# One loop over both tiles' experts: the near tile's transposes, router and logits in the far part, natural keys in halves

## The chip, the cores and the metric

The kernel runs on the 8 cores of one Trainium2 chip, each with its own half of one batch entry's tokens; no core waits for another. The metric is the device time of the slowest core, in microseconds.

## What is computed

Four layers, each of them a cross-attention and a feed-forward network behind a layer norm. The change lies in layer 0's feed-forward network, a mixture of 8 experts of which each token takes the best two, and in the keys of layer 1's attention:

```python
x = x + _L0_xattn_ref(_layernorm(x), ctx)
x = x + _L0_ffn_ref(_layernorm(x), wg1, bg1, wg2, w_in, w_out)
#   logits = gelu(xn @ wg1 + bg1) @ wg2;  gates of the best two experts, from a softmax
#   y = sum over experts e of gate[e] * (gelu(xn @ w_in[e]) @ w_out[e])
x = x + _L1_xattn_ref(_layernorm(x), ctx, ctx, mask, W_q, W_k, W_v, W_proj, b_proj)   # 16 heads
x = x + _L1_ffn_ref(_layernorm(x), w1, conv_w, conv_b, w2)
...
```

## The kernel before

Each core works on two tiles of tokens: FAR (slot 0; 128 tokens and a halo of 16, 144 columns) and NEAR (slot 1; 256 tokens). The work of each engine is written out by hand, one block for each engine, and the engines meet by semaphores. TensorE writes into two rings of four banks: `act_bank`, emptied by ScalarE, and `dve_bank`, emptied by VectorE. A bank is opened (`open_a`, `open_v`) when the one four places earlier in its ring has been freed; banks are freed in order.

Layer 0's experts run in `l0_ffn` (TensorE: line 499), for FAR and then for NEAR. For a tile: `norm_t` transposes the normed tokens, ScalarE copies them to `XT`; the router (`wg1`) gives `GT`; the logits (`wg2`) go to VectorE, which makes the gates; then for each expert an up-projection (`expert_up`, two matmuls, GELU on ScalarE) one expert ahead, what `beside(e)` puts in, and a down-projection (`expert_down`), which VectorE adds to `X` times the gate (line 1650). The FAR tile's halo rows have their own down-projections, four experts at a time (`halo_down`, after experts 4 and 7); VectorE weighs them (`halo_first_half`, `halo_experts`, lines 1662 and 1668), TensorE sums them (`halo_sum`), and VectorE adds the sum (line 1672). Then comes the FAR tile's next norm (statistics on VectorE, power -0.5 on GpSimd at line 1364, XN on VectorE at line 1577), which layer 1's queries of FAR need; TensorE transposes it in the near part (`queries_norm`, at near expert 1).

VectorE's gates (`l0_gates`, line 1629) are a chain of small operations, each of which waits for the one before (`link`): maximum and subtraction, then the search of the two best experts (`first_best` twice, lines 1622 to 1626, and lines 1636, 1638), then, when GpSimd has raised e to the shifted logits (`gate_exps`, line 1438), the last four (lines 1640 to 1643).

GpSimd, in order: the far gates' exponentials, the masks (lines 1370 to 1372), the natural keys of layer 1 (`keys_natural`, KBN, line 1376, one product for all 16 heads), the FAR norm's power, the near gates' exponentials, the grouped keys (KBM and KBL, lines 1384 and 1386). Layer 1's first scores (`natural_scores`, near experts 4 to 7) wait for KBN and the masks; the halo's scores wait for QHX (VectorE, line 1790).

Around the change, VectorE's order is:

```python
            l0_gates(FAR)
            expert_sums(FAR, 0, 2, beside_l0_far)
            halo_experts()
            layer_norm(FAR)
            l0_gates(NEAR)
            expert_sums(NEAR, 2 * NE, 2, beside_l0_near)
            layer_norm(NEAR)
```

Of the kernel before, what the change touches and what calls it, by code (L numbers as in the profile page):

```python
# [31 lines left out]
F32 = mybir.dt.float32  # L32
# [9 lines left out]
P = 128  # L42
# [85 lines left out]
def build(nc, t, out):  # L128
    ctx = ExitStack()
    with ctx:  # L130
# [225 lines left out]

        def hidden_of(n, n_cols):

            return HTF[:, n, :] if n < 2 * NE else HT[:, n % NHT, 0:n_cols]
# [21 lines left out]
        def _(pe):  # L381
# [16 lines left out]
            def wait_a(*holds):  # L398

                pe.wait_ge(act_free, a_no[holds] + 1)  # L400
# [86 lines left out]
            def halo_sum():  # L487

                pe.wait_ge(halo_gated, 1)
                b = open_v("halo_sum")  # L490
                mm(b[0:HR, 0:D], w["tok32"], halo_part[:, 1, :]).then_inc(dve_filled, 1)
# [7 lines left out]
            def l0_ffn(s, beside):  # L499
                norm_t(1, s)  # L500
                wait_a("XT", 1, s)
                wait_loaded(pe, "l0_0")
                b = open_a("GT", s)
                mm(b[0:32, 0:COLS[s]], w["wg1"], XT[s][:, 0:COLS[s]]).then_inc(act_filled, 1)
                base = s * 2 * NE

                def up(e):
                    for i, (a, _) in enumerate(L0_CHUNKS):
                        if s == 0 and e == a:
                            wait_loaded(pe, f"l0_{i}")  # L510
                    for k in range(2):
                        expert_up(base + 2 * e + k, s, w_in[e][:, k * P:(k + 1) * P])

                up(0)
                if s == NEAR:
                    halo_sum()
                wait_a("GT", s)
                b = open_v("l0_logits", s)
                mm(b[:, 0:NE], GT[s][:, 0:P], w["wg2"])
                mm(b[:, NE:2 * NE], GT[s][:, P:2 * P], w["wg2"]).then_inc(dve_filled, 1)  # L520
                for e in range(NE):
                    if e + 1 < NE:
                        up(e + 1)
                    beside(e)
                    expert_down(base + 2 * e, [w_out[e][:, k * D:(k + 1) * D] for k in range(2)], s)
                    if s == FAR and e in (4, NE - 1):
                        halo_down(e // J - (e == 4))


            def kv_products(a):  # L530
# [36 lines left out]
            def natural_scores(a, s, first, end):  # L567

                if first == 0:
                    wait_a("QTC", a, s)  # L570
                    pe.wait_ge(kbn_ready, a + 1)
                    if a == 0:
                        pe.wait_ge(mask_ready, 1)
                for x in range(first, end):
                    i, c = divmod(x, NCH)
                    k = rows(s)[i]
                    n = min(CH, H - c * CH)
                    b = open_v("natural", a, s, i, c)
# [232 lines left out]


            def beside_l0_far(e):
                if e == 2:
                    weight_sums()
                if e == 3:
                    k_transposes(0)

            def beside_l0_near(e):
                if e == 1:  # L820
                    queries_norm(0, FAR)
                if e == 2:
# [153 lines left out]
            kv_products(0)  # L976
            pe.wait_ge(consts_bf, 1)
            keep_warm(3)
            l0_ffn(FAR, beside_l0_far)
            l0_ffn(NEAR, beside_l0_near)  # L980
            attention1()
            keep_warm(3)
            k_transposes(1)
# [39 lines left out]
        def _(act):  # L1023
# [41 lines left out]
            def l0_ffn(s, beside):  # L1065
                norm_t(1, s)
                b = bank("GT", s)
                if s == 0:
                    wait_loaded(act, "l0_0")
                if s == NEAR:  # L1070
                    act.activation(GT[s][:], b[0:32, 0:2 * P], ACT.Gelu, bias=w["bg1"]).then_inc(act_free, 1)
                else:
                    act.activation(GT[s][:, 0:P], b[0:32, 0:P], ACT.Gelu, bias=w["bg1"])
                    halo = b[0:32, P:P + HR].rearrange("p (o t) -> p o t", o=1).broadcast_to([32, P // HR, HR])
                    act.activation(GT[s][:, P:2 * P].rearrange("p (o t) -> p o t", t=HR), halo, ACT.Gelu, bias=w["bg1"]).then_inc(act_free, 1)
                for k in range(2):
                    hidden(s * 2 * NE + k, COLS[s])
                for e in range(NE):
                    if e + 1 < NE:
                        for k in range(2):  # L1080
                            hidden(s * 2 * NE + 2 * (e + 1) + k, COLS[s])
                    beside(e)

            def weight_sums():

# [224 lines left out]
                l3_relu(1)  # L1310

            def beside_l0_far(e):
                if e == 3:
                    k_transposes(0)

            def beside_l0_near(e):
# [12 lines left out]
            k3_root()  # L1329
            ready(ACT.Gelu)  # L1330
            weight_sums()
            l0_ffn(FAR, beside_l0_far)
            l0_ffn(NEAR, beside_l0_near)
            ready(ACT.Exp)
            attention1()
            ready(ACT.Silu)
# [17 lines left out]
        def _(pool):  # L1354
# [16 lines left out]
                pool.tensor_scalar(MT[:], masks_raw[:, a:b].bitcast(U8), BIG, -BIG, ALU.mult, ALU.add)  # L1371
                pool.tensor_scalar(ML[:], masks_raw[0:CR, b:b + MT_WORDS].bitcast(U8), BIG, -BIG, ALU.mult, ALU.add).then_inc(mask_ready, 1)

            def keys_natural(a):
                pool.wait_ge(act_free, a_no["KTC", a] + 1)
                pool.tensor_tensor(KBN[a][:], KTC[a][:].bitcast(F32).rearrange("p (o c) -> p o c", o=1).broadcast_to([P, H, C]),
                                   w["ind16"].rearrange("p (h o) -> p h o", o=1).broadcast_to([P, H, C]), ALU.mult).then_inc(kbn_ready, 1)

            def keys_grouped(a, first=0, end=G):
                if first == 0:  # L1380
# [129 lines left out]
        def _(dve):  # L1510
# [117 lines left out]
            def l0_gates(s):  # L1628
                L, M = lg[s], gm[s]
                b = bank("l0_logits", s)  # L1630
                free(cp(L[:, 0], b[:, 0:2 * NE].rearrange("p (t e) -> p t e", e=NE)))
                freed()
                link(red(M[:, 0, :], L[:, 0], AX, ALU.max))
                tt(L[:, 5], L[:, 0], over(M[:, 0, :], NE), ALU.subtract).then_inc(l0_shifted, 1)
                first_best(L, M, 0, 1)
                link(stt(L[:, 2], L[:, 1], -3.0e38, L[:, 0], ALU.mult, ALU.add))
                first_best(L, M, 2, 3)
                link(tt(L[:, 3], L[:, 3], L[:, 1], ALU.add))
                dve.wait_ge(l0_exps, s + 1)
# [629 lines left out]
```

## Time and profile before

| | us |
|---|---|
| timed runs | 174.9 and 176.2, median 175.55 |
| profiled execution, its own time | 173.68 |
| its span, first to last instruction, of the slowest core | 171.9 |
| spans of the 8 cores | 169.0 to 171.9 |
| TensorE busy | 161.6 (94%) |
| VectorE busy | 123.8 (72%) |
| ScalarE busy | 89.6 (52%) |
| GpSimd busy | 60.0 (35%) |

The profile is of one execution, and its rows are those of the slowest core (core 4). PE is TensorE, DVE is VectorE, ACT is ScalarE, POOL is GpSimd. The experts of layer 0 run from 19.4 to 55.6 us of the span, the far ones until 33.2. What lies between the span and the execution's own time is 1.8 us.

### The profile page before, as it was taken

The numbers are of one execution on the slowest core, as the hardware profiler recorded it, in microseconds if no ns is written. First come the engines' busy times: TensorE is split into PE (matmuls) and PEld (weight loads), VectorE is DVE, ScalarE is ACT, GpSimd is POOL, SyncE is SP. The second block draws the span as 40 slices with busy tenths as digits, with TensorE's granted clock in tenths as the row PEclk, the third lists the DMA queues.
The fourth block names the chain that finished last, engine by engine and source line by source line (L and its number), as shares of the span: only waits on it lengthen the run. The fifth ranks groups of instructions, "written<-read, shape, count | busy, mean of one in ns | idle before, by whom it ended". The sixth has DMA issues, their size and how long they took to land.

```text
span 171.9 us, 3786 instructions; the slowest of 8 cores (169.0 to 171.9 us)
## 1 busy us (share of the span) xinstructions
PE 161.6 (94%) x1332; PEld 130.7 (76%) x1332; DVE 123.8 (72%) x465; ACT 89.6 (52%) x242; POOL 60.0 (35%) x105
## 2 busy tenths in 40 slices
PE   6699999899899999999999999999999898999994
PEld 6576697778688775556668899979988796776993
DVE  6637787437987796978656996769568799845782
ACT  2056844344315463037636676639136774777581
POOL 8600359518940599012001000220425624401340
PEclk9969999999999999999999999999999999999999
DMA  5899980000000000000000000000000000000001
GB/s 71 259 307 341 363 249 33 0 4 0 0 0 4 2 0 0 4 0 0 4 0 0 4 2 0 19 0 17 0 0 4 0 2 0 4 0 4 0 4 31
DMA packets 2962, 7.43 MB, mean 43 GB/s; under 512 B 368, under 2 KB 1664, under 8 KB 2816
## 3 DMA queue, kind: packets, MB, share of 16 engines
q1 hardware_dynamic: 2768, 7.12, 13.7%
q8 instruction: 11, 0.18, 0.4%
q10 hardware_dynamic: 176, 0.07, 0.2%
q14 instruction: 7, 0.06, 0.1%
HBM read 6.93 MB, written 0.13 MB: 41 GB/s over the span
## 4 chain that ended last, share of the span: by engine, by line
PE 72%; DVE 11%; ACT 5%; POOL 4%; issue 3%; DMA 2%; POOLq 1%; SPq 0%; DVEq 0%
PE act_bank L406 36%; PE dve_bank L406 25%; PE act_bank L410 7%; PE dve_bank L410 3%; DMA X<-in_x 2%; DVE CV L1880 2%; POOL lg L1438 2%; POOL rstd L1364 1%; DVE stats L1556 1%; DVE XN L1577 1%; DVE X L1650 1%; DVE mv L1561 1%; ACT XT L1038 1%; ACT QS L1038 1%; POOL pack_l L1417 1%
## 5 line engine op out<-in xcount | busy, mean ns | idle before, releaser
L406 PE MATMUL act_bank<-ones_row 128*128 128x128 f32 x304 | 41.5, 286 | 1.4 <-POOL mv L1453 1.4
L1364 POOL TENSOR_TENSOR rstd<-mv,mhalf 128x1 f32<-128x1 f32 (+2 forms) x21 | 13.2, 630 | 79.7 <-DVE mv L1561 79.7
L406 PEld LDWEIGHTS act_bank<-ones_row 128*128 128x128 f32 x304 | 38.6, 201 | 1.8 <-POOL mv L1453 1.4
L406 PE MATMUL act_bank<-XT,pack_l 128*128 128x144 f32 (+4 forms) x92 | 19.1, 330 | 1.2 <-ACT XT L1038 1.2
L1062 ACT ACTIVATE probs_or_hidden<-act_bank 128x144 f32<-128x144 f32 (+1 forms) x32 | 10.3, 336 | 15.0 <-PE act_bank L406 14.6
L1125 ACT ACTIVATE probs_or_hidden<-act_bank 128x512 f32<-128x512 f32 (+4 forms) x36 | 15.0, 473 | 5.8 <-PE act_bank L406 5.7
L1784 DVE TENSOR_REDUCE QN<-dve_bank 128x3 f32<-128x462 f32 (+1 forms) x30 | 15.6, 574 | 1.9 <-PE dve_bank L406 1.8
L1650 DVE SCALAR_TENSOR_TENSOR X<-dve_bank,GATE,X 128x128 f32<-128x128 f32 x40 | 13.2, 346 | 3.7 <-PE dve_bank L406 2.9
L406 PEld LDWEIGHTS act_bank<-XT,pack_l 128*128 128x128 f32 (+1 forms) x92 | 13.2, 187 | 3.4 <-ACT XT L1038 1.8
L406 PE MATMUL dve_bank<-pack_l,probs_or_hidden 128*128 128x128 f32 (+1 forms) x128 | 14.9, 280 | 0.2 <-ACT KS L1038 0.2
L406 PEld LDWEIGHTS dve_bank<-pack_l,probs_or_hidden 128*128 128x128 f32 (+1 forms) x128 | 13.1, 171 | 0.9 <-issue 0.5
L406 PE MATMUL act_bank<-QS,KBM 128*128 128x128 f32 (+2 forms) x64 | 13.2, 313 | 0.4 <-ACT QS L1038 0.2
L1038 ACT ACTIVATE XT<-act_bank 128x128 f32<-128x128 f32 (+2 forms) x14 | 4.2, 302 | 17.5 <-PE act_bank L410 17.3
L406 PEld LDWEIGHTS act_bank<-QS,KBM 128*128 128x128 f32 x64 | 10.6, 197 | 1.7 <-ACT QS L1038 0.8
L406 PE MATMUL dve_bank<-KBN,QTC 128*128 128x462 f32 (+1 forms) x30 | 11.3, 450 | 0.1
L1577 DVE TENSOR_SCALAR XN<-X,mv,rstd 128x128 f32<-128x128 f32 (+1 forms) x24 | 7.5, 339 | 5.4 <-POOL rstd L1364 5.2
L1384 POOL TENSOR_TENSOR KBM<-KS,pack_consts 128x512 fp32r<-128x512 f32 x8 | 8.3, 1040 | 5.4 <-DVE GATE L2012 4.5
L1806 DVE RECIPROCAL r<-dve_bank 128x4 f32<-128x4 f32 (+2 forms) x20 | 3.2, 178 | 8.4 <-PE dve_bank L410 7.9
L1038 ACT ACTIVATE UT<-act_bank 128x128 f32<-128x128 f32 (+2 forms) x16 | 4.9, 307 | 6.5 <-PE act_bank L406 6.4
L406 PE MATMUL act_bank<-probs_or_hidden,VA 128*32 128x128 f32 (+2 forms) x128 | 7.8, 315 | 0.2 <-ACT probs_or_hidden L1125 0.2
L1106 ACT ACT_TABLE_LOAD x6 | 7.7, 1283 | 0.1
L410 PE MATMUL act_bank<-pack_ident,XN 128*128 128x128 f32 (+1 forms) x20 | 5.2, 298 | 2.5 <-DVE XN L1577 2.2
(303 smaller groups left out, 350.3 us busy)
## 6 DMA issues: line engine op xcount, KB each, us to landing
pack_l<-in_l SPq DMA_DIRECT2D x2, 768.0 KB, 11.8
pack_l2f<-in_l2f SPq DMA_DIRECT2D x1, 1024.0 KB, 17.9
pack_l<-in_l SPq DMA_DIRECT2D x1, 648.0 KB, 14.4
pack_l<-in_l SPq DMA_DIRECT2D x1, 640.0 KB, 18.7
pack_l<-in_l SPq DMA_DIRECT2D x1, 532.5 KB, 8.6
pack_l1f<-in_l1f SPq DMA_DIRECT2D x1, 512.0 KB, 7.5
rows<-in_rows SPq DMA_DIRECT2D x1, 460.0 KB, 12.9
pack_l<-in_l SPq DMA_DIRECT2D x1, 392.0 KB, 9.1
```

What stands on the lines that cost most here:

```text
L406: return pe.matmul(o, lhs, rhs, start=start, stop=stop, **k)
L410: return pe.matmul(o, i, (ident if id_ is None else id_)[0:k, 0:k], start=True, stop=True, is_transpose=True)
L1038: act.activation(dst, src(b), ACT.Copy).then_inc(act_free, 1)
L1062: ins = act.activation(o, i, ACT.Gelu) if bias is None else act.activation(o, i, ACT.Gelu, bias=bias)
L1106: act.activation(spare[:, n_ready[0]:n_ready[0] + 1], spare[:, 0:1], func)
L1125: act.activation(PT[g % 2][:, j0 * n:j0 * n + m], b[:, 0:m], ACT.Exp).then_inc(act_free, 1)
L1364: pool.tensor_tensor(rstd[:, n, 0:k], mv[:, n, 0:k, 1], mhalf[:, 0:k], ALU.pow).then_inc(norm_rstd, 1)
L1384: pool.tensor_tensor(KBM[a][:, g], KS[:, g, 0:P].rearrange("p (o c) -> p o c", o=1).broadcast_to([P, J, P]), o1.broadcast_to([P, J, P]), A ...
L1438: pool.tensor_tensor(lg[s][:, 6].rearrange("p t e -> p (t e)"), euler[:], lg[s][:, 5].rearrange("p t e -> p (t e)"), ALU.pow).then_inc(l0_ ...
L1577: last = ts(XN[s][0:k, i, :], X[s][0:k, i, :], mean(n, i, k), rstd[0:k, n, i:i + 1], ALU.subtract, ALU.mult)
L1650: last = stt(X[s][0:k, i, :], b[0:k, i * D:(i + 1) * D], GATE[s][0:k, i, e:e + 1], X[s][0:k, i, :], ALU.mult, ALU.add)
L1784: free(red(QN[s][0:k, i, c * CH:c * CH + n, 3 * E8], b[0:k, 0:n * C].rearrange("p (h c) -> p h c", c=C), AX, ALU.max, negate=True))
```

## The change

`l0_ffn` becomes one loop over 16 experts, the far tile's 8 and then the near tile's, so that the first near up-projection stands ahead of the last far down-projection. The near tile's transposes stand beside far expert 1, its router beside expert 2, its logits beside expert 3, and these go into a bank of ScalarE, which copies them to SBUF for VectorE. The sum of the halo stands beside near expert 0. Two warming matmuls are added behind the far transposes. VectorE's gates are cut in three: the near tile's maximum and subtraction stand ahead of the end of the far gates, its search of the best two ahead of the addition of far expert 4, its last four operations ahead of that of far expert 6. GpSimd takes the near exponentials right behind the far ones, then the first half of the natural keys, the FAR norm's power, the second half, and the masks. The index in `hidden_of` names the same places as before.

```diff
             def l0_ffn(beside):
+                def up(n):
+                    s, e = divmod(n, NE)
 ...
+                norm_t(1, FAR)
+                keep_warm(2)
+                wait_loaded(pe, "l0_0")
+                router(FAR)
                 up(0)
 ...
+                logits(FAR)
+                for n in range(2 * NE):
+                    s, e = divmod(n, NE)
+                    if n + 1 < 2 * NE:
+                        up(n + 1)
+                    beside(n)
+                    expert_down(2 * n, [w_out[e][:, k * D:(k + 1) * D] for k in range(2)], s)
+                    if n in (4, NE - 1):
+                        halo_down(n // J - (n == 4))
 ...
-                    pe.wait_ge(kbn_ready, a + 1)
+                    pe.wait_ge(kbn_ready, (2, 3)[a])
 ...
             def beside_l0_far(e):
+                if e == 1:
+                    norm_t(1, NEAR)
                 if e == 2:
+                    router(NEAR)
+                if e == 3:
+                    logits(NEAR)
                     weight_sums()
-                if e == 3:
                     k_transposes(0)
 
             def beside_l0_near(e):
+                if e == 0:
+                    halo_sum()
 ...
+            def logits_near():
+                drain(("l0_logits", NEAR), lg[NEAR][:, 0].rearrange("p t e -> p (t e)"), first(2 * NE))
 ...
-            def keys_natural(a):
+            def keys_natural(a, first, end):
 ...
             gate_exps(FAR)
+            gate_exps(NEAR)
+            keys_natural(0, 0, H // 2)
+            power()
+            keys_natural(0, H // 2, H)
             masks()
-            keys_natural(0)
-            power()
-            gate_exps(NEAR)
             keys_grouped(0)
 ...
             def beside_l0_far(e):
                 if e == 1:
                     halo_gate_columns()
-                if e == 2:
+                if e == 3:
                     weight_means()
+                if e == 4:
+                    l0_gates_mid(NEAR)
                 if e == 5:
                     halo_first_half()
+                if e == 6:
+                    l0_gates_end(NEAR)
 ...
-            l0_gates(FAR)
+            l0_gates_start(FAR)
+            l0_gates_mid(FAR)
+            l0_gates_start(NEAR)
+            l0_gates_end(FAR)
             expert_sums(FAR, 0, 2, beside_l0_far)
             halo_experts()
             layer_norm(FAR)
-            l0_gates(NEAR)
             expert_sums(NEAR, 2 * NE, 2, beside_l0_near)
```

VectorE before, from the FAR tile's second norm on (XN0 is the normed FAR tile; lg1 and gm1 are the near tile's logits and maxima, dve_bank1 the bank that TensorE left them in):

```order
L1577 TENSOR_SCALAR XN0<-X0,mv,rstd 128x128
L1577 TENSOR_SCALAR XN0<-X0,mv,rstd 16x128
L1631 COPY lg1<-dve_bank1 128x16
L1633 TENSOR_REDUCE gm1<-lg1 128x2
L1634 TENSOR_TENSOR lg1<-lg1,gm1 128x16
L1622 TENSOR_REDUCE gm1<-lg1 128x2
L1623 TENSOR_TENSOR lg1<-lg1,gm1 128x16
```

All of the near gates stood behind that norm. VectorE in the change, from the addition of far expert 3 (dve_bank1 holds its down-projection) on:

```order
L1681 SCALAR_TENSOR_TENSOR X0<-dve_bank1,GATE0,X0 128x128
L1644 TENSOR_REDUCE gm1<-lg1 128x2
L1645 TENSOR_TENSOR lg1<-lg1,gm1 128x16
L1646 TENSOR_TENSOR lg1<-lg1,pack_consts 128x16
L1647 TENSOR_REDUCE gm1<-lg1 128x2
L1648 TENSOR_TENSOR lg1<-lg1,gm1 128x16
```

and, seven operations on, from the end of the search on (dve_bank2 holds down-projection 4, dve_bank3 the halo's first half, dve_bank0 down-projection 5):

```order
L1666 TENSOR_TENSOR lg1<-lg1 128x16
L1681 SCALAR_TENSOR_TENSOR X0<-dve_bank2,GATE0,X0 128x128
L1693 TENSOR_SCALAR XR0<-dve_bank3,halo_gate 128x128
L1681 SCALAR_TENSOR_TENSOR X0<-dve_bank0,GATE0,X0 128x128
L1671 TENSOR_REDUCE gm1<-lg1 128x2
```

The search now stands between the far additions of experts 3 and 4, and the end of the gates behind that of expert 5.

TensorE before, from far down-projection 6 on (two matmuls into dve_bank1; 7 into dve_bank2, the halo's second half into dve_bank3; XN1 and XT1 are the near tile's):

```order
L406 MATMUL dve_bank1<-pack_l0_2,probs_or_hidden 128x128 x2
L406 MATMUL dve_bank2<-pack_l0_2,probs_or_hidden 128x128 x2
L406 MATMUL dve_bank3<-pack_l0_1,probs_or_hidden 32x128
L406 MATMUL dve_bank3<-pack_l0_2,probs_or_hidden 32x128 x3
L406 MATMUL dve_bank3<-pack_l0_1,probs_or_hidden 32x128
L406 MATMUL dve_bank3<-pack_l0_2,probs_or_hidden 32x128 x3
L410 MATMUL act_bank1<-pack_ident,XN1 128x128 x2
L406 MATMUL act_bank2<-XT1,pack_l0_0 32x256
L406 MATMUL act_bank3<-XT1,pack_l0_0 128x256
```

TensorE in the change, from the same down-projection on:

```order
L406 MATMUL dve_bank1<-pack_l0_2,probs_or_hidden 128x128 x2
L406 MATMUL act_bank0<-XT1,pack_l0_0 128x256
L406 MATMUL act_bank1<-XT1,pack_l0_0 128x256
L406 MATMUL dve_bank2<-pack_l0_2,probs_or_hidden 128x128 x2
L406 MATMUL dve_bank3<-pack_l0_1,probs_or_hidden 32x128
```

The first near up-projection stands ahead of far down-projection 7, and no transposes, router or logits stand behind it. Down-projection 7 takes dve_bank2, the bank of down-projection 4.

## Rows read from the trace of the kernel before

**Rows 1.** The page: TensorE's busy time, and its granted clock in 40 slices.
```profile
PE 161.6 (94%) x1332; PEld 130.7 (76%) x1332; DVE 123.8 (72%) x465; ACT 89.6 (52%) x242; POOL 60.0 (35%) x105
...
PEclk9969999999999999999999999999999999999999
```

**Rows 2.** Chain that ended last: start us, us, what, from 36 to 47 us.
```profile
36.15 0.29 DVE X L1672
...
39.22 2.91 POOL lg L1438
...
46.58 0.79 DVE QHX L1790
```

**Rows 3.** Busy us (instructions) of PE, PEld, DVE, ACT, POOL, then clock, DMA.
```profile
47.41:57.40 9.99, 9.99 (x67) 8.04 (x67) 7.65 (x23) 3.36 (x7) 2.15 (x8) 1.00 0.01 2
```

**Rows 4.** Timeline of TensorE: start us, us, what, count [idle before <-releaser].
```profile
25.46 0.44 PE L410 MATMUL act_bank<-pack_ident,KH 128*128 128x128 f32 x2
...
27.79 0.68 PE L406 MATMUL dve_bank<-pack_l,probs_or_hidden 128*128 128x128 f32 x4 [0.17 <-ACT KS L1038]
...
28.80 1.18 PE L406 MATMUL dve_bank<-pack_l,probs_or_hidden 128*128 128x128 f32 x20
...
33.20 0.44 PE L410 MATMUL act_bank<-pack_ident,XN 128*128 128x128 f32 x2
34.11 1.68 PE L406 MATMUL act_bank<-XT,pack_l 128*32 128x256 f32 x6 [0.47 <-ACT XT L1038]
35.72 0.39 PE L406 MATMUL dve_bank<-XR,pack_consts 128*16 128x128 f32 x2
36.04 0.61 PE L406 MATMUL dve_bank<-pack_l,GT 32*128 32x8 f32 x4
36.58 1.13 PE L406 MATMUL act_bank<-XT,pack_l 128*128 128x256 f32 x4
37.55 1.05 PE L406 MATMUL dve_bank<-pack_l,probs_or_hidden 128*128 128x128 f32 x8
...
39.30 0.43 PE L410 MATMUL act_bank<-pack_ident,XN 128*128 128x128 f32 x2
...
47.41 0.34 PE L406 MATMUL dve_bank<-KTC,QHX 128*128 128x154 f32 x1 [0.72 <-DVE QHX L1790]
```

**Rows 5.** Timeline of GpSimd, 26 to 47 us.
```profile
26.32 0.70 POOL L1370 TENSOR_SCALAR MN<-masks_raw 128x616 bf16<-128x616 uint8 x1
...
28.30 4.30 POOL L1376 TENSOR_TENSOR KBN<-KTC,pack_consts 128x2464 fp32r<-128x2464 f32 x1
...
39.22 2.90 POOL L1438 TENSOR_TENSOR lg<-euler,lg 128x16 f32<-128x16 f32 x1 [1.20 <-DVE lg L1634]
42.09 1.04 POOL L1384 TENSOR_TENSOR KBM<-KS,pack_consts 128x512 fp32r<-128x512 f32 x1
43.09 0.36 POOL L1386 TENSOR_TENSOR KBL<-KS,pack_consts 128x104 fp32r<-128x104 f32 x1
...
46.03 1.04 POOL L1384 TENSOR_TENSOR KBM<-KS,pack_consts 128x512 fp32r<-128x512 f32 x1
```

**Rows 6.** Timeline of VectorE, 28 to 47 us.
```profile
28.73 1.13 DVE L1650 SCALAR_TENSOR_TENSOR X<-dve_bank,GATE,X 128x128 f32<-128x128 f32 x3
...
38.05 0.59 DVE L1577 TENSOR_SCALAR XN<-X,mv,rstd 128x128 f32<-128x128 f32 x2 [0.81 <-POOL rstd L1364]
...
39.06 0.16 DVE L1622 TENSOR_REDUCE gm<-lg 128x2 f32<-128x16 f32 x1
...
41.37 0.17 DVE L1638 TENSOR_TENSOR lg<-lg 128x16 f32<-128x16 f32 x1
...
42.51 0.65 DVE L1642 TENSOR_TENSOR lg<-lg 128x16 f32<-128x16 f32 x1
43.19 0.28 DVE L1643 TENSOR_TENSOR GATE<-lg,gm 128x16 f32<-128x16 f32 x1
...
46.58 0.78 DVE L1790 TENSOR_TENSOR QHX<-QTC,pack_consts 128x256 fp32r<-128x256 f32 x1
```

More of the change, by code:

```diff
@@ L357, in hidden_of @@
         def hidden_of(n, n_cols):
-            return HTF[:, n, :] if n < 2 * NE else HT[:, n % NHT, 0:n_cols]
+            return HTF[:, n, :] if n < 2 * NE else HT[:, (n - 2 * NE) % NHT, 0:n_cols]
         a_no, v_no = {}, {}
@@ L497, in weight_sums, with router, logits @@
                 mm(b[:, 0:2], ones_row[:], wsum[:, 0:2]).then_inc(dve_filled, 1)
-            def l0_ffn(s, beside):
-                norm_t(1, s)
+            def router(s):
                 wait_a("XT", 1, s)
-                wait_loaded(pe, "l0_0")
                 b = open_a("GT", s)
                 mm(b[0:32, 0:COLS[s]], w["wg1"], XT[s][:, 0:COLS[s]]).then_inc(act_filled, 1)
-                base = s * 2 * NE
-                def up(e):
+            def logits(s):
+                wait_a("GT", s)
+                b = (open_v if s == FAR else open_a)("l0_logits", s)
+                mm(b[:, 0:NE], GT[s][:, 0:P], w["wg2"])
+                mm(b[:, NE:2 * NE], GT[s][:, P:2 * P], w["wg2"]).then_inc(dve_filled if s == FAR else act_filled, 1)
@@ L508, in up, with l0_ffn @@
+            def l0_ffn(beside):
+                def up(n):
+                    s, e = divmod(n, NE)
                     for i, (a, _) in enumerate(L0_CHUNKS):
-                        if s == 0 and e == a:
+                        if n == a:
                             wait_loaded(pe, f"l0_{i}")
                     for k in range(2):
-                        expert_up(base + 2 * e + k, s, w_in[e][:, k * P:(k + 1) * P])
-                up(0)
-                if s == NEAR:
-                    halo_sum()
@@ L517, in l0_ffn @@
[L517 to L527, printed above, removed]
+                        expert_up(2 * n + k, s, w_in[e][:, k * P:(k + 1) * P])
@@ L978, in _ @@
             keep_warm(3)
-            l0_ffn(FAR, beside_l0_far)
-            l0_ffn(NEAR, beside_l0_near)
+            l0_ffn(lambda n: beside_l0_far(n) if n < NE else beside_l0_near(n - NE))
             attention1()
@@ L1063, in hidden, with router @@
                 ins.then_inc(act_free, 1)
-            def l0_ffn(s, beside):
-                norm_t(1, s)
+            def router(s):
                 b = bank("GT", s)
-                if s == 0:
-                    wait_loaded(act, "l0_0")
                 if s == NEAR:
@@ L1075, in l0_ffn @@
                     act.activation(GT[s][:, P:2 * P].rearrange("p (o t) -> p o t", t=HR), halo, ACT.Gelu, bias=w["bg1"]).then_inc(act_free, 1)
+            def logits_near():
+                drain(("l0_logits", NEAR), lg[NEAR][:, 0].rearrange("p t e -> p (t e)"), first(2 * NE))
+            def l0_ffn(beside):
+                norm_t(1, FAR)
+                wait_loaded(act, "l0_0")
+                router(FAR)
                 for k in range(2):
-                    hidden(s * 2 * NE + k, COLS[s])
-                for e in range(NE):
-                    if e + 1 < NE:
+                    hidden(k, COLS[FAR])
+                for n in range(2 * NE):
+                    if n + 1 < 2 * NE:
                         for k in range(2):
-                            hidden(s * 2 * NE + 2 * (e + 1) + k, COLS[s])
-                    beside(e)
+                            hidden(2 * (n + 1) + k, COLS[(n + 1) // NE])
+                    beside(n)
             def weight_sums():
@@ L1312, in beside_l0_far @@
             def beside_l0_far(e):
+                if e == 1:
+                    norm_t(1, NEAR)
+                if e == 2:
+                    router(NEAR)
                 if e == 3:
+                    logits_near()
                     k_transposes(0)
@@ L1331, in _ @@
             weight_sums()
-            l0_ffn(FAR, beside_l0_far)
-            l0_ffn(NEAR, beside_l0_near)
+            l0_ffn(lambda n: beside_l0_far(n) if n < NE else beside_l0_near(n - NE))
             ready(ACT.Exp)
@@ L1372, in masks @@
                 pool.tensor_scalar(ML[:], masks_raw[0:CR, b:b + MT_WORDS].bitcast(U8), BIG, -BIG, ALU.mult, ALU.add).then_inc(mask_ready, 1)
-            def keys_natural(a):
+            def keys_natural(a, first, end):
                 pool.wait_ge(act_free, a_no["KTC", a] + 1)
-                pool.tensor_tensor(KBN[a][:], KTC[a][:].bitcast(F32).rearrange("p (o c) -> p o c", o=1).broadcast_to([P, H, C]),
-                                   w["ind16"].rearrange("p (h o) -> p h o", o=1).broadcast_to([P, H, C]), ALU.mult).then_inc(kbn_ready, 1)
+                n = end - first
+                pool.tensor_tensor(KBN[a][:, first:end], KTC[a][:].bitcast(F32).rearrange("p (o c) -> p o c", o=1).broadcast_to([P, n, C]),
+                                   w["ind16"][:, first:end].rearrange("p (h o) -> p h o", o=1).broadcast_to([P, n, C]), ALU.mult).then_inc(kbn_ready, 1)
             def keys_grouped(a, first=0, end=G):
@@ L1626, in first_best, with l0_gates_start, l0_gates_mid @@
                 link(tt(L[:, k], L[:, k], over(M[:, 7, :], NE), ALU.is_equal))
-            def l0_gates(s):
+            def l0_gates_start(s):
                 L, M = lg[s], gm[s]
-                b = bank("l0_logits", s)
-                free(cp(L[:, 0], b[:, 0:2 * NE].rearrange("p (t e) -> p t e", e=NE)))
-                freed()
+                if s == FAR:
+                    b = bank("l0_logits", s)
+                    free(cp(L[:, 0], b[:, 0:2 * NE].rearrange("p (t e) -> p t e", e=NE)))
+                    freed()
+                else:
+                    dve.wait_ge(act_free, a_no["l0_logits", s] + 1)
                 link(red(M[:, 0, :], L[:, 0], AX, ALU.max))
                 tt(L[:, 5], L[:, 0], over(M[:, 0, :], NE), ALU.subtract).then_inc(l0_shifted, 1)
+            def l0_gates_mid(s):
+                L, M = lg[s], gm[s]
                 first_best(L, M, 0, 1)
@@ L1638, in l0_gates, with l0_gates_end @@
                 link(tt(L[:, 3], L[:, 3], L[:, 1], ALU.add))
+            def l0_gates_end(s):
+                L, M = lg[s], gm[s]
                 dve.wait_ge(l0_exps, s + 1)
```

## The prediction

> **What bounds the kernel now.** I read the page first: TensorE is busy for 161.6 of 171.9 us and its granted clock is at the full level (2.4 GHz) in all but one of the forty slices [rows 1]. So the end moves if work on TensorE goes, or if its waits go or come. The stretch that the change touches is layer 0's experts, from 19.4 to 55.6 us. The chain of waits says that this stretch is not TensorE alone: it leaves TensorE at 36.15 us for the far tile's last addition and its norm, spends 2.91 us in GpSimd's power for the near gates, goes on through VectorE's gates, additions and QHX, and comes back to TensorE at 47.41 [rows 2, 4]. From there to 57.4 TensorE is busy 9.99 of 9.99 us [rows 3]: whatever is won or lost by 47.41 is handed on whole.
>
> TensorE's waits in that stretch are few [rows 4]: 0.17 us ahead of down-projection 3 (put down to ACT, but that one had long been done; the bank comes free when VectorE has added down-projection 0), 0.47 at the seam for the copy of the near tile's transposes, 0.72 for QHX. Together 1.36 us: the most that the change can win here.
>
> **The change on TensorE.** Nothing is removed but waits; two warming matmuls are added where TensorE waits for ScalarE's copy of the far transposes (a wait of the kind that is 0.47 us at the seam), and cost nothing while that wait covers them; if it did not, two small matmuls, 0.2 us. Moved from the seam into the far part: two transposes (0.44 us), the near router (34.11 to 35.72 is router and first up-projection, 1.61; an up-projection alone is 36.58 to 37.55, 0.97; so 0.64) and the near logits (36.04 to 36.58, 0.54) [rows 4]. That is 1.62; as the ends of matmuls overlap I take 1.5 us, which is in the program either way. Without waits, TensorE would come to the far tile's second norm transposes at 39.30 - 0.17 - 0.47 = 38.65 us, 0.65 earlier than now.
>
> **The change on VectorE and GpSimd.** Here I walk the new order, in the time of the trace before.
> 1. The keys' transposes took 25.46 to 27.62 and down 3 follows them; with 1.5 us put ahead, down 3 starts at 27.79 - 0.17 + 1.5 = 29.1. The near logits end some 2.3 us ahead of it, at 26.8. ScalarE's copy and the hand-over take 0.4 (the 0.47 at the seam is such a pair): 27.2.
> 2. VectorE's near maximum and subtraction, 0.4 us: 27.6. They stand ahead of the end of the far gates, whose four operations (0.17 each, with hand-overs 0.7) now end at 28.3. Only then can the far additions start, but TensorE asks for the first freed bank at 29.1 only: no cost there, and the 0.17 is gone.
> 3. GpSimd's near power, 2.90 us [rows 5], runs from 27.7 to 30.6. Then comes the first half of the natural keys: 4.30 / 2 = 2.15 us [rows 5], from 30.6 to 32.75.
> 4. VectorE adds down 0, the halo gates, down 1, down 2, the weight means and down 3 (0.38 an addition [rows 6], 0.4 and 0.3 for the others) until 30.5. Then stand the twelve linked operations that pick the near tile's two best experts, 39.06 to 41.54 = 2.48 us [rows 6].
>
> Steps 3 and 4 meet. In the rows before, the gates' product that starts at 42.51 takes 0.65 us, and ends at 43.16, 0.03 after GpSimd's KBM (42.09 to 43.13); the next, 0.28, ends 0.03 after KBL; QHX at 46.58 takes 0.78 and runs past KBM's end at 47.07 [rows 5, 6]. The same forms take 0.17 elsewhere in the gates. So a product with both inputs in SBUF waits for the end of the GpSimd product that runs. The Trainium skill says so too (SBUF — State Buffer, "Who interferes with whom"): such a VectorE instruction shares a read interface with GpSimd, held for a whole instruction; the rows agree, and by it step 4's term is the full wait. While the power runs, gates go at their 0.2 us pace (39.06 to 41.54), so the power holds nobody. Additions of expert outputs, which read a bank, kept 0.38 under KBN (28.73). No row has the best-two search under KBN. Its cost lies between 0 and 2.15 us. I take 2.0, as KBN is a product like KBM: the second of the twelve wants to start at 30.75 and ends at 32.8, the search at 34.9 instead of 33.0.
>
> 5. What is queued behind: the addition of down 4 (35.3), halo first half (35.65), down 5 (36.05), the end of the near gates (0.7, GpSimd idle: 36.7), down 6 and 7 (37.5), the halo's second half (37.9). TensorE's down 7 needs the bank of down 4. Before it started about 33.2 - 1.2 = 32.0 (one down and one halo are 1.18 together, at 28.80 [rows 4]); with 1.3 for the shift of down 3 and 0.97 for the up-projection now ahead of it, TensorE is there at 34.25 and waits until 35.4: 1.15 us. The halo sum then waits for 37.9 plus 0.15: 0.4 us more.
> 6. From the start of the halo sum to XN it was 35.72 to 38.65, 2.93 us [rows 4, 6]; now 38.05 to 41.0. Before, logits, two up-projections and a down lay beside it; the logits and one up are gone from there (1.5 us), and TensorE waits for about 0.9 us. The far transposes start at 41.05: 1.75 us later than at 39.30.
> 7. After that the gates are long ready, VectorE is no longer behind, and QHX (at 46 to 47) is there before TensorE wants it at 48.4: the 0.72 goes. The second half of the keys and the masks (2.15, and 26.32 to 28.30 for the three mask operations [rows 5], after the norm's power at 40.3) are ready at 44.5 and needed at 47.6: nothing.
>
> Sum: 1.15 + 0.4 + 0.9 - 0.17 - 0.47 - 0.72 = +1.1 by waits, 1.75 - 0.72 = +1.0 by the walk. I take +1.0 us, and nothing later that takes it back, as TensorE is full from there. The profiled execution's own time is 173.68 (span 171.9 and 1.8 around it): 174.7. The timed runs are 174.9 and 176.2, median 175.55; the mean of all three is 174.9, which I take as base: 175.9 us.
>
> **The rivals.**
> - *The search is not held up* (VectorE's reads get in between GpSimd's). Then step 4 ends at 33.0, TensorE meets no bank that isn't free, the halo sum starts when TensorE gets there (36.45), XN is at 39.4: +0.1 at the transposes, and with the 0.72 it is -0.6: 174.3. For it speaks that all rows of VectorE under KBN kept their length; against it that none of these reads SBUF twice.
> - *The second half is worse than the first* (slower). The norm's power releases both XN and, as GpSimd's next, the second half. If XN's two operations wait for it, 2.15 us come on top of step 6, TensorE stands idle all that time: +3.2, 178.1; it decides as soon as XN's operations, too, wait for a GpSimd product that runs. XN before ran beside nothing (38.05) [rows 6], so no row excludes it. Against it: XN's operations read one tensor each, and the additions, with one besides the bank, kept 0.38 under KBN (28.73). The Trainium skill (same section) counts tensor_scalar among the operations that can take both interfaces in their fast modes; by that the time would be this rival's. XN's two operations take 0.59 us [rows 6], as much for each as an addition that reads a bank, so I give it little.
> - *All waits go* and the norm's latency is covered: -1.36, 173.6. Against it: step 6 needs 2.93 us of cover and finds under 2.1.
>
> **How the numbers follow.** 0.68 for the forecast, 0.17 for the first rival, 0.09 for the second, 0.06 for the third. The forecast's own range, from a search held for 1.6 to 2.15 us and runs that scatter by 0.7, is 175.0 to 177.0. The range that leaves out 2 in 10 reaches to the rivals: 173.9 to 177.9. About 2% (3.5 us) is what a measurement of this kernel can tell from no change. The waits that could go are 1.36 us in all, so faster by that much gets 0.01; slower needs the second rival and more, 0.05; the rest 0.94.
>
> **What would show it.** Right, if in the changed kernel's trace one of the early products of the near gates is about 2 us long and ends with the first KBN half, TensorE waits some 1 us before the last far down-projection and again before the halo sum and the second far transposes, and not for QHX. Wrong, if these operations keep 0.2 us, if XN is long, or if TensorE runs through the seam without waiting.

## The result, and the profile after

The changed kernel is slower: the ratio of its time to that of the kernel before is 1.0324 [1.0252, 1.0395], three timed executions of 178.2 to 178.6 us against five of 171.8 to 173.6. (The comparison leaves out executions in which the cores of one die ran longer at a lower clock, down to a mean of 0.82, and those over 1.5% above the fastest of their kernel.) The forecast was 175.9 us, which is +1.0; measured are +5.6.

The profiled execution took 180.11 us, its span 178.3 on core 6. The spans of the 8 cores are 172.4 to 178.3 us, their mean clocks 1.00 to 0.96; before they were 169.0 to 171.9 and 0.99 to 1.00. The page of after, TensorE's busy time and clock, beside [rows 1]:

```profile
PE 165.0 (93%) x1336; PEld 133.3 (75%) x1336; DVE 127.1 (71%) x464; ACT 89.9 (50%) x243; POOL 60.2 (34%) x106
...
PEclk9858999999699999999999999999999999999999
```

Four matmuls more, yet 3.4 us more busy time: part of the matmuls ran at half clock. Besides the 8, 5 and 8 at the start there is a 6 in the eleventh slice, 44.6 to 49.0 us. The chain of after that ended last, start, us and what, beside [rows 2]:

```profile
32.24 2.23 DVE lg L1645
...
41.25 0.71 POOL rstd L1384
...
41.99 3.05 DVE XN L1599 x2
...
45.08 0.49 PE act_bank L410 x2
45.57 2.00 PE dve_bank L406 x8
47.57 1.60 PE act_bank L406 x4
...
51.05 0.87 PE act_bank L406 x4
```

GpSimd's power for the near gates is gone from it. Two VectorE lines are new: one product of the search with 2.23 us and the FAR tile's second XN with 3.05, which was 0.59 [rows 6]. The up-projection behind the transposes takes 1.60 us, a later one 0.87. GpSimd of after, beside [rows 5], columns as there:

```profile
29.33 2.90 POOL L1459 TENSOR_TENSOR lg<-euler,lg 128x16 f32<-128x16 f32 x1 [1.70 <-DVE lg L1659]
32.19 2.25 POOL L1397 TENSOR_TENSOR KBN<-KTC,pack_consts 128x1232 fp32r<-128x1232 f32 x1
41.25 0.70 POOL L1384 TENSOR_TENSOR rstd<-mv,mhalf 128x2 f32<-128x2 f32 x1 [6.82 <-DVE mv L1583]
41.92 2.24 POOL L1397 TENSOR_TENSOR KBN<-KTC,pack_consts 128x1232 fp32r<-128x1232 f32 x1
44.25 0.71 POOL L1390 TENSOR_SCALAR MN<-masks_raw 128x616 bf16<-128x616 uint8 x1
```

VectorE of after, beside [rows 6]:

```profile
32.04 0.17 DVE L1644 TENSOR_REDUCE gm<-lg 128x2 f32<-128x16 f32 x1
32.24 2.22 DVE L1645 TENSOR_TENSOR lg<-lg,gm 128x16 f32<-128x16 f32 x1
34.50 0.18 DVE L1646 TENSOR_TENSOR lg<-lg,pack_consts 128x16 f32<-128x16 f32 x1
...
35.54 0.17 DVE L1645 TENSOR_TENSOR lg<-lg,gm 128x16 f32<-128x16 f32 x1
...
41.99 3.04 DVE L1599 TENSOR_SCALAR XN<-X,mv,rstd 128x128 f32<-128x128 f32 x2 [0.81 <-POOL rstd L1384]
...
51.73 0.48 DVE L1821 TENSOR_TENSOR QHX<-QTC,pack_consts 128x256 fp32r<-128x256 f32 x1
```

Read the two side by side. The search's product starts at 32.24, with GpSimd's first half of KBN, and ends at 34.46, when that half ends (32.19 + 2.25 = 34.44); the same line takes 0.17 at 35.54, when GpSimd has nothing to do. XN starts at 41.99, 0.07 after the second half. Its two operations, taken singly, are 2.26 and 0.86 us: the first ends within 0.1 us of the second half (44.16), the second within 0.1 of the first mask (44.25 + 0.71). TensorE of after, beside [rows 4]:

```profile
37.08 1.26 PE L406 MATMUL dve_bank<-pack_l,probs_or_hidden 128*128 128x128 f32 x20 [1.08 <-DVE X L1681]
...
39.66 0.39 PE L406 MATMUL dve_bank<-XR,pack_consts 128*16 128x128 f32 x2 [0.27 <-DVEq L1701]
...
45.08 0.49 PE L410 MATMUL act_bank<-pack_ident,XN 128*128 128x128 f32 x2 [3.08 <-DVE XN L1599]
...
53.77 0.40 PE L406 MATMUL dve_bank<-KTC,QHX 128*128 128x154 f32 x1
```

The wait for QHX (0.72) is gone; 1.08, 0.27 and 3.08 have come. The stretches around the longest wait, columns as in [rows 3] (the clock stands third from the end):

```profile
38.00:45.00 7.00, 3.74 (x31) 2.42 (x22) 5.44 (x14) 1.54 (x4) 3.61 (x3) 1.00 0.00 0
45.00:49.00 4.00, 3.92 (x14) 3.49 (x15) 1.14 (x5) 0.68 (x2) 3.84 (x7) 0.57 0.00 0
49.00:52.00 3.00, 3.00 (x22) 2.55 (x21) 1.83 (x7) 1.10 (x4) 3.00 (x6) 1.00 0.00 0
```

The granted clock is full while TensorE waits and falls to the half level (1.2 GHz) from 45.5 to 48.9, just when it has work again. Seven of the 8 cores fall to the half level for 3.4 or 6.8 us, and the fall begins between 1 us ahead of the end of that wait and 1 us behind it; core 0 does not fall. Five of the 8 also fall for 3.4 us at 26 to 32 us, in the far part, where none did in the profile before.

To separate waits from clock I measure, on a core that keeps the full clock, from the first product of the search on the far tile's gates (line 1623 before, 1645 after) to the first QS copy of layer 1: 33.68 us before, 37.06 after (core 0 of each). This is the full-clock distance below. So the waits cost 3.4 us, and what is left of 5.6, some 2 us, is clock. The traces agree: on cores 4 and 6, which fell for 3.4 us behind the wait, the same stretch is 1.64 us longer than on core 0, and 2.7 to 2.8 on cores 2, 3 and 7, which fell for 6.8. The falls in the far part cost nothing here: on cores 1, 2, 3 and 7 the transposes come as long after the far gates as on core 0, as the lost time lies in the waits of 1.08 and 0.27.

### The profile page after: what moved, and what is told of

The parts are those of the page before. It is cut to its first block, busy times and chain, and to the rows that moved or that the text cites. A ratio compares the mean times of both kernels' runs of the same rounds, so it can differ in the third digit from the quotient of the medians.

```text
span 178.3 us, 3794 instructions; the slowest of 8 cores (172.4 to 178.3 us)
## 1 busy us (share of the span) xinstructions
PE 165.0 (93%) x1336; PEld 133.3 (75%) x1336; DVE 127.1 (71%) x464; ACT 89.9 (50%) x243; POOL 60.2 (34%) x106
## 4 chain that ended last, share of the span: by engine, by line
PE 71%; DVE 16%; ACT 5%; DMA 2%; issue 2%; POOL 2%; POOLq 0%; SPq 0%; DVEq 0%; ACTq 0%
PE act_bank L406 36%; PE dve_bank L406 25%; PE act_bank L410 7%; PE dve_bank L410 3%; DVE XN L1599 3%; DMA X<-in_x 2%; DVE X L1681 2%; DVE CV L1911 2%; POOL rstd L1384 1%; DVE lg L1645 1%; DVE stats L1578 1%; DVE mv L1583 1%; ACT QS L1049 1%; POOL pack_l L1438 1%; POOLq L130 0%
## 5 line engine op out<-in xcount | busy, mean ns | idle before, releaser
L406 PE MATMUL act_bank<-ones_row 128*128 128x128 f32 x308 | 42.3, 287 | 1.4 <-POOL mv L1474 1.4
L406 PEld LDWEIGHTS act_bank<-ones_row 128*128 128x128 f32 x308 | 39.1, 201 | 1.8 <-POOL mv L1474 1.4
L406 PE MATMUL act_bank<-XT,pack_l 128*128 128x144 f32 (+4 forms) x92 | 19.8, 339 | 0.4 <-ACT XT L1049 0.4
L406 PE MATMUL dve_bank<-pack_l,probs_or_hidden 128*128 128x128 f32 (+1 forms) x128 | 15.9, 290 | 1.1 <-DVE X L1681 1.1
L406 PEld LDWEIGHTS dve_bank<-pack_l,probs_or_hidden 128*128 128x128 f32 (+1 forms) x128 | 13.9, 179 | 2.4 <-ACT probs_or_hidden L1073 2.1
L406 PEld LDWEIGHTS act_bank<-XT,pack_l 128*128 128x128 f32 (+1 forms) x92 | 13.8, 193 | 2.4 <-issue 0.6
L1599 DVE TENSOR_SCALAR XN<-X,mv,rstd 128x128 f32<-128x128 f32 (+1 forms) x24 | 9.9, 441 | 5.4 <-POOL rstd L1384 5.2
L410 PEld LDWEIGHTS act_bank<-pack_ident,XN 128*128 128x128 f32 (+1 forms) x20 | 2.9, 151 | 7.7 <-DVE XN L1599 4.8
```

What stands on the lines that cost most here:

```text
L406: return pe.matmul(o, lhs, rhs, start=start, stop=stop, **k)
L410: return pe.matmul(o, i, (ident if id_ is None else id_)[0:k, 0:k], start=True, stop=True, is_transpose=True)
L1599: last = ts(XN[s][0:k, i, :], X[s][0:k, i, :], mean(n, i, k), rstd[0:k, n, i:i + 1], ALU.subtract, ALU.mult)
```

## The experiments

Four theories. **A**: XN waits for GpSimd's second half, and TensorE's idle 3 us is followed by the half clock. **B**: VectorE is late by what the change put into the far part. **C**: the half clock behind the transposes has nothing to do with that wait. **D**: the half clock in the far part follows TensorE's thin matmuls that now stand together (near logits, sum columns, key transposes).

**XN first.** GpSimd takes the second half only when XN is written:

```diff
             power()
+            pool.wait_ge(xn_ready[FAR], xn_no(2, FAR))
             keys_natural(0, H // 2, H)
```

> The change, but GpSimd waits for XN of the far tile's second norm before it takes the second half of the natural keys. Theory A (XN waits for the second half, TensorE stands idle for 3 us, its clock falls for one or more windows): XN's two operations take 0.35 us each, TensorE's wait ahead of the far transposes falls from 3.1 to about 0.9 us, no slice at half clock, and the time is about 1 us above the kernel before (ratio 1.000 to 1.012). Theory B (the far part is late by VectorE's added work, and the clock falls by itself in this kernel): XN is short, but the ratio stays above 1.02 and the half-clock stretches stay. The first half still lies beside the search: one of its products takes 2.2 us by both.

Measured: 1.0071 [1.0036, 1.0105]. VectorE of its core 0, then TensorE:

```profile
37.80 0.59 DVE L1600 TENSOR_SCALAR XN<-X,mv,rstd 128x128 f32<-128x128 f32 x2 [0.81 <-POOL rstd L1384]
```

```profile
38.44 0.49 PE L410 MATMUL act_bank<-pack_ident,XN 128*128 128x128 f32 x2 [0.63 <-DVE XN L1600]
```

XN is 0.59 again (GpSimd's second half now starts behind it, at 38.47), TensorE waits 0.63, no core falls behind the transposes (three fall in the far part), and the full-clock distance is 34.62 us: 2.44 us of the 3.38 were this hold. B falls as the main cause: VectorE had the same work. What is left of it is the search, which is still held (2.22).

**TensorE kept busy while it waits.** 26 warming matmuls ahead of the far transposes, and 13 in a second kernel, the holds as in the change:

```diff
                 if e == 1:
+                    keep_warm(13)
                     queries_norm(0, FAR)
```

> The change, with 26 warming matmuls (0.11 us each, 2.9 us) ahead of the far transposes in the near part, where TensorE waits for XN. Theory A: XN still takes 2.26 and 0.86 us, and the transposes start as late as in the change, but the granted clock stays full; the time is 2 to 3 us above the kernel before (ratio 1.010 to 1.020), as on the one core of the change that kept its clock. Theory C (the idle time doesn't set the clock): half-clock stretches stay, ratio 1.03.

> The change with 13 warming matmuls ahead of the far transposes in the near part (0.22 us each by the run with 26, so 2.8 us in a wait of 3.07). Theory A: XN still takes 2.26 and 0.86 us, the transposes start no later than in the change, counted from the far gates, but no half-clock stretch follows them; ratio 1.012 to 1.020, less than the change's 1.032. Theory C (idle time doesn't set the clock): half-clock stretches follow as in the change, ratio 1.03.

With 26: 1.0355 [1.0315, 1.0394]. I mis-sized it: a warming matmul is 0.22 us (two records), so 26 are 5.7 us against a wait of 3.07, and the transposes came 2.6 us later. With 13: 1.0132 [1.0022, 1.0242]. Its core 6, TensorE and then the stretch behind the transposes:

```profile
37.92 3.06 PE L406 MATMUL act_bank<-ones_row 128*128 128x128 f32 x26
41.16 0.49 PE L410 MATMUL act_bank<-pack_ident,XN 128*128 128x128 f32 x2 [0.18 <-DVE XN L1600]
```

```profile
41.00:45.00 4.00, 3.84 (x26) 3.26 (x27) 1.94 (x9) 1.35 (x4) 3.79 (x8) 1.00 0.00 0
```

XN is held as long as in the change, the distance at full clock is the same (37.07 us), and none of the 8 cores falls behind the transposes. C falls: the wait, not the transposes, brings the half clock. By the two ratios (1.0324 / 1.0132) the clock is worth 1.9%, some 3 us; their intervals together leave 1 to 5.5, which holds the 1.6 to 2.8 of the traces.

**Another cut.** The keys in 14 and 2 heads instead of 8 and 8:

```diff
-            keys_natural(0, 0, H // 2)
+            keys_natural(0, 0, 14)
             power()
-            keys_natural(0, H // 2, H)
+            keys_natural(0, 14, H)
```

> The change with the natural keys cut into 14 and 2 heads. Theory A (a VectorE operation that reads SBUF twice, or copies in SBUF, waits for the GpSimd product that runs): the long product of the search takes about 3.7 to 3.9 us, XN's first operation 0.5 to 0.7, its second as long as the first mask operation holds it, up to 0.9; TensorE's idle time moves from ahead of the far transposes (3.07 to about 1) to ahead of the last far down-projection (1.08 to about 2.6).

VectorE of its profile, then GpSimd:

```profile
31.18 3.26 DVE L1645 TENSOR_TENSOR lg<-lg,gm 128x16 f32<-128x16 f32 x1
...
41.96 1.49 DVE L1599 TENSOR_SCALAR XN<-X,mv,rstd 128x128 f32<-128x128 f32 x2 [0.81 <-POOL rstd L1384]
```

```profile
30.62 3.79 POOL L1397 TENSOR_TENSOR KBN<-KTC,pack_consts 128x2156 fp32r<-128x2156 f32 x1
...
41.90 0.70 POOL L1397 TENSOR_TENSOR KBN<-KTC,pack_consts 128x308 fp32r<-128x308 f32 x1
```

One execution, 176.85 us. Both holds follow the length of GpSimd's piece: the search's product ends with the larger one (30.62 + 3.79 = 34.41, 31.18 + 3.26 = 34.44), XN's first operation is 0.72. TensorE's wait for XN falls to 1.53 on this core, where about 1 was expected. On five cores the wait ahead of down-projection 7 is now 2.63 us, and four of these fall behind it, at 35.5 to 35.9.

**The first half out of the way**, alone and with XN first: GpSimd waits for a semaphore that VectorE sets at the end of the near gates.

```diff
+            pool.wait_ge(near_gated, 1)
             keys_natural(0, 0, H // 2)
```

> The change, but GpSimd takes the first half of the natural keys after the near gates are done; the second half still stands right behind the norm's power. Theory A: the search's products take 0.17 to 0.22 us, XN still takes 2.26 and 0.86; the far transposes start about 1.6 us earlier than in the change, counted from the far gates, and TensorE waits for XN about as long as in the change; ratio 1.01 to 1.03, depending on the clock. If the ratio falls under 1.005, the first hold was the costly one and theory A is wrong about the second.

> The change, but GpSimd takes the first half of the natural keys after the near gates are done and the second half after XN of the far tile's second norm. Theory A: no product of the search over 0.25 us, XN 0.35 us, TensorE's waits ahead of the last far down-projection and the halo sum go, some 0.9 us stay ahead of the far transposes, 0.7 ahead of the halo's scores is gone; 0.6 us below the kernel before (ratio 0.993 to 1.003). Theory B: no gain over the change from this, ratio above 1.02.

Alone, it has no time that can be compared; its profile has the search's product at 0.18 us, XN still at 2.26 and 0.86, and the far transposes 1.65 us earlier, counted from the far gates, than in the change (cores 2 and 3). The wait for XN is 3.07 us, as in the change, and all 8 cores fall to half clock within 1.1 us of its end. With both, each XN operation is at most 0.35, only the 0.63 us wait is left, and the full-clock distance is 32.96 us: 1.66 less than with XN first and 0.72 less than before. Yet the ratio was 1.0073 [1.0037, 1.0110], outside what I expected. Cores 0, 1, 4 and 6 had the half clock at 27 to 33 us, which cost them 1.5 to 2.1 us (34.5 and more in place of 32.96), and the slowest core counts. With XN first such a fall cost nothing: its cores 3, 5 and 7 fell there too and have the same distance as the others. The waits of 1.08 and 0.27 took it in, and these went with the search's hold.

**What comes of the far part's clock.** Two attempts on both halves cleared: the key transposes beside far expert 5, and three warming matmuls ahead of them.

> Both halves clear of VectorE as before (first half behind the near gates, second behind XN), and the transposes of the keys stand beside far expert 5, no longer right behind the near router, logits and weight sums. Theory D (the stretch at half clock between 26 and 33 us, on half of the cores, comes from the thin matmuls that now stand together there): no core falls there; ratio 0.993 to 1.002. Otherwise (the stretch has another cause): half of the cores fall as before, ratio 1.007.

> Both halves clear of VectorE, and three full warming matmuls (0.65 us) ahead of the transposes of the keys. Theory D: fewer cores fall between 26 and 33 us, and the time is at the kernel before's (ratio 0.997 to 1.005). Otherwise: as many fall, and the ratio is 1.007 plus 0.004.

The first was 1.0203 [1.0152, 1.0255]: without the key transposes TensorE waits 1.48 us ahead of down-projection 3, whose bank VectorE frees only when the near logits are in, and 7 of 8 cores fall. That tests the wait, not D. The second was 0.9988 [0.9908, 1.0068], with 3 of 8 cores falling: no answer. So the next kernels set the thin matmuls apart and cleared that wait as well:

```diff
                 if e == 2:
                     router(NEAR)
+                    k_transposes(0)
                 if e == 3:
                     logits(NEAR)
                     weight_sums()
-                    k_transposes(0)
 ...
-            l0_gates_start(NEAR)
             l0_gates_end(FAR)
 ...
                 if e == 3:
+                    l0_gates_start(NEAR)
                     weight_means()
```

and two of them also take FAR's second transposes and its queries one near expert later (beside 2 and 3), to cover the 0.63 us.

> Both halves of the natural keys out of VectorE's way, as in the kernel where only the clock of the far part was left (ratio 1.0073), and the thin matmuls of TensorE set apart: the transposes of layer 1's keys stand beside far expert 2, the near logits beside expert 3, with an up- and a down-projection between them; VectorE takes the near maximum and subtraction ahead of the addition of far expert 3, so that the far additions no longer wait for the near logits. Theory D (thin matmuls that stand together are what the half clock at 26 to 33 us follows): none of the 8 cores falls there, TensorE has no wait above 0.3 us in the far part, a core at full clock goes from the far gates to the first QS in 33.0 us (before 33.7), and the ratio is 0.996 (0.992 to 1.000). Rival (what stands beside the key transposes is not what sets it): 3 to 5 of 8 cores fall as before, ratio 1.003 to 1.010.

> Both halves out of the way, thin matmuls together as in the change, and layer 1's far transposes and queries one near expert later (beside near experts 2 and 3), so that the 0.63 us wait ahead of the transposes has another up- and down-projection (1.7 us) beside it. Waits: none ahead of the transposes; QHX may be late by 0 to 0.5 us. On a core at full clock, far gates to first QS 32.4 us (32.96 with the wait). Theory D: cores still fall at 26 to 33 us, 3 to 5 of 8, and the ratio is 1.003 (0.998 to 1.008). If fewer than 2 fall, D loses its control.

> Both edits: thin matmuls apart, far transposes and queries one near expert later. Theory D: no core falls in the far part, no wait ahead of the transposes, 32.4 us from the far gates to the first QS on a full-clock core, ratio 0.992 (0.988 to 0.997), faster than both kernels. Rival: 3 to 5 cores fall and the ratio is 1.000 to 1.006.

On this chip all three came out below the kernel before, each by less than the 2% that the prediction named as what can be told apart: 0.9826 [0.9740, 0.9913] apart, 0.9855 [0.9762, 0.9949] later, 0.9860 [0.9778, 0.9941] both. The distances at full clock are as expected or better: 32.96, 32.12 and 32.12 us. D was not decided: 2, 2 and 1 of 8 cores fell, and the kernel before lost its clock often there too. A stretch of 3.4 us at half clock lowers a core's mean clock by 0.01 (3.4 x 0.5 / 170), so the stretches of an execution can be counted, all 8 cores together, where no core's mean clock is under 0.9: 5.0 for the kernel before on this chip (7 executions, standard error 1.4), 2.2 and 3.2 on the two chips of the earlier runs (18 each, 0.4 and 0.5). The 1.5 in the next expectation counts only the executions that a ratio is made of. Two kernels ran again side by side:

> The same kernel as the one with thin matmuls apart and the far transposes one near expert later, on whichever chip comes, with more rounds and beside the kernel with only both halves out of the way. On a core that keeps the full clock 32.1 us from the far gates to the first QS (before 33.7), which is 1.6 us or 0.9% of the time: the ratio is 0.990 (0.982 to 0.997) whatever the chip if theory D holds, since then half clock stretches are no more frequent than in the kernel before (cores with clock below 0.995 in the timed runs, counted for both). Rival: the earlier 0.986 was that chip, on which the kernel before also lost its clock often (5 stretches an execution against 1.5 on the others); then on a chip where before loses it rarely this kernel loses it 4 to 8 times and the ratio is 0.998 to 1.006.

> Both halves out of the way and nothing else, beside the same runs of before: on one chip 1.0073. Theory D: 5 to 9 half clock stretches an execution, more than the kernel with thin matmuls apart on the same chip, ratio 1.003 to 1.010. Rival (the chip sets it): as many stretches as that kernel, and a ratio 0.5% above it, which is what the 0.84 us between their waits is worth.

Measured: 0.9956 [0.9917, 0.9995] for thin matmuls apart and transposes later, 1.0067 [1.0024, 1.0109] for both halves cleared alone. Stretches an execution: 3.5 before (22 executions), 5.3 apart and later (11), 8.3 cleared alone (12; the standard errors are 0.3 to 0.5). In the profiles 1 core of 8 falls at 26 to 32 us with them apart, 6 of 8 with them together. The same six microseconds of core 6, first together, then apart:

```profile
26.00:32.00 6.00, 6.00 (x42) 4.84 (x42) 4.74 (x26) 1.81 (x6) 2.90 (x1) 0.72 0.03 14
```

```profile
26.00:32.00 6.00, 6.00 (x58) 5.56 (x58) 4.50 (x24) 2.62 (x11) 2.90 (x1) 1.00 0.06 21
```

TensorE is busy for 6.00 of 6.00 us in both (the work in them is not the same, so the 42 and 58 matmuls do not compare). Over the profiles of all kernels but two (the one without a comparable time and the one with the 1.48 us wait) 33 of 72 cores of changed kernels fell at 26 to 33 us with the thin matmuls together, and 4 of 24 with them apart; on the two chips that ran both, 8 of 16 and 4 of 24. So D holds on this chip in its direction, and the timed counts agree with it. It is not the whole cause: 5.3 is above 3.5, single stretches at 8 to 19 us are in every kernel, and which core falls differs from execution to execution. What remains of it was not separated.

The waits of that kernel are gone as well; TensorE of its core 6, at the second transposes and the halo's scores:

```profile
37.75 0.43 PE L410 MATMUL act_bank<-pack_ident,XN 128*128 128x128 f32 x2
...
42.97 0.40 PE L406 MATMUL dve_bank<-KTC,QHX 128*128 128x154 f32 x1
```

## Why the prediction was wrong

- **Steps 1 to 4 held**, apart from one bound. The near logits reach VectorE ahead of the end of the far gates, down-projection 3 does not wait, the power holds nobody (0.17 us operations at 29.36 to 31.8), and the second of the search's twelve operations is held by the first half: 2.22 us where the forecast took 2.0 of 0 to 2.15. The bound was passed because the half itself takes 2.25, not 4.30 / 2.
- **Step 5 held.** Waits of 1.08 and 0.27 us were forecast as 1.15 and 0.4.
- **Step 6 failed**, and it is the step that made the prediction wrong. It put 2.93 us from the halo sum to XN and 0.9 of waiting, with XN at its old 0.59. XN took 3.04 and TensorE waited 3.08. With XN's hold taken away the step is right: 0.63 where 0.9 was said. The hold was in the prediction as the second rival, "The second half is worse than the first", priced at +3.2 and given 0.09. The waits measured +3.4 us. What I got wrong is the ground on which it was put aside: "XN's operations read one tensor each", like the additions that kept 0.38 under KBN. An addition reads a bank and one tensor of SBUF; XN reads and writes SBUF alone, and takes its mean and power from SBUF too. No row had XN itself beside a GpSimd product, but the trace of the kernel before has rows that bear on it, and the prediction did not look at them. First VectorE, then GpSimd:

```profile
22.02 0.21 DVE L1688 COPY KN<-KH 128x128 f32<-128x128 f32 x1
...
30.12 0.35 DVE L1662 TENSOR_SCALAR XR<-dve_bank,halo_gate 128x128 f32<-128x128 f32 x1 [0.26 <-PE dve_bank L406]
...
62.41 0.62 DVE L1689 COPY KNL<-KH 26x128 f32<-26x128 f32 x1
62.54 0.55 DVE L1688 COPY KN<-KH 128x128 f32<-128x128 f32 x1
```

```profile
60.90 3.97 POOL L1428 TENSOR_SCALAR pack_l1f<-pack_l1f 128x512 f32<-128x512 f32 x2
```

An operation of XN's kind and size that reads a bank kept 0.35 under KBN. Copies from SBUF to SBUF, with one input, took 0.55 to 0.62 beside GpSimd and 0.21 beside nothing (one, at 62.27, kept 0.21 there too). So the rows speak for a source in SBUF as the difference, and against the prediction's ground; no run varied it by itself. Equal durations of XN and of an addition, each alone, say nothing of what happens beside GpSimd. The Trainium skill (SBUF — State Buffer, "Who interferes with whom") lists tensor_scalar among those that can take both interfaces in their fast modes, and the rows agree that XN is held: 0.35 us alone, 2.26 beside the product.

- **The mask** that follows the second half held XN's other operation for 0.86 us, 0.5 more than alone. Rival two did not have this, nor any step.
- **The clock was in no sum.** The prediction counted an idle TensorE by its length. After 3.08 us of it 7 of 8 cores worked at half clock for 3.4 or 6.8 us: 1.6 to 2.8 us of time by the traces, about 3 by the kernel that filled the wait. That is why the time went past rival two's, which was priced at +3.2 us where +5.6 were measured.
- **Step 7 held.** QHX, the masks and the keys are in time, the 0.72 is gone. Without XN's hold the sum comes out as forecast: +0.94 us at full clock (34.62 - 33.68) for +1.0. The bill for the waits of the change: XN's hold +2.44, the search's +1.66, the rest -0.72 (0.17, 0.47 and 0.72 gone, 0.63 new), together +3.38.
- **The first rival** (the search not held, -0.6) was wrong as a forecast, but its price was near: -0.72 for -0.6 with both holds cleared. The third rival (all waits go, -1.36) needed both holds cleared and one more edit: with the transposes one near expert later as well it is -1.56.

## What to carry to other kernels

When a long GpSimd product is cut and put behind a small operation that also releases VectorE, list what VectorE starts in each piece's time: an operation of 0.35 us that reads SBUF alone took the length of the piece here, and one wait on GpSimd, for VectorE's short operation, gave back 2.44 us here, and no new wait came of it. Price a wait of TensorE of some 3 us at more than its length, and look at the clock of all cores behind it; where the wait can't go, filling it may help: throw-away matmuls gave back about 1.9% here, twice as many gave nothing back (1.0355). And compare waits on cores that kept their clock: on the slowest core, half clock stretches hide gains of 1 us. A wait can hide them too: when it goes, they begin to cost.

## What was not expected of the hardware

- A VectorE operation with one tensor and two columns of SBUF as inputs (128x128, float32) took 0.35 us alone, 2.26 beside a GpSimd product of 2.24 and 0.72 beside one of 0.70; the same on 16 rows took 0.33 alone and 0.86 beside a GpSimd conversion of the masks from uint8 to bf16 (0.71).
- TensorE fell to half clock without any wait: busy 6.00 of 6.00 us, the granted clock was 0.72 over that stretch, on 6 of 8 cores, after 2.9 us of logits, sum columns and key transposes in one piece; with an up- and a down-projection between them on 1 of 8.
- The kernel before lost its clock 2.2, 3.2, 3.5 and 5.0 times an execution on four chips (standard errors 0.4, 0.5, 0.3 and 1.4). That the chip sets it is not shown: the executions on one chip differ among themselves as well.
